# One attention unit in eight is transposed by VectorE blocks and a trip through DRAM instead of by TensorE

## The diff under test

- Unit 1 of every group is not transposed by TensorE. VectorE transposes it in blocks of 32x32, in one instruction, into the tile `blocks`. Four DMAs write this to the DRAM tensor `turned` (in runs of 128 B), and one DMA reads it back into `pT` in rows of 4 KB.
- `pT` holds the eight key tiles of one query tile in one run (`[P, PAIR, NT, P]`, before `[P, NT, PAIR, P]`).
- Of the 14 moves left in a group VectorE makes five and ScalarE nine. The orders of all engines are written anew, by groups of eight units.
- The row sums go through DRAM as well: four writes and one read for each batch of groups, where 16 small DMAs stood.
- The adjacency tiles are loaded straight into the mask buffers, and GpSimd makes each mask in two halves with a temporary of 512 columns.
- SyncE's order is new: the trips are set between its other transfers.

```diff
+SPILLED = 1
+DVE_HALVES = ((2, 1), (4, 0), (4, 1), (5, 0), (7, 1))
+def spilled(u):
+    return u % GROUP_UNITS == SPILLED
+def by_dve(u, half):
+    return (u % GROUP_UNITS, half) in DVE_HALVES
+TURNED = [(u, half) for u in range(UNITS) for half in range(2) if not spilled(u)]
+TURN = {turned: i for i, turned in enumerate(TURNED)}
...
-            pT = [sb(f"pT{i}", [P, NT, PAIR, P], units) for i in range(T_SLOTS)]
-        pT = pT[:4] + pT[-1:] + pT[4:-1]
+            pT = [sb(f"pT{i}", [P, PAIR, NT, P], units) for i in range(T_SLOTS)]
+        turned = nc.dram_tensor("turned", (HD, GH * NT, P), fp32, kind="Internal").ap()
+        sums = nc.dram_tensor("sums", (GH, HD, GH, NG, PAIR), fp32, kind="Internal").ap()
...
+            def spill_blocks(n):
+                sp.wait_ge(blocks_done, n + 1)
+                if n > 0:
+                    sp.wait_ge(fill_ld, DMA * n)
+                for b in range(GH):
+                    sp.dma_start(turned[:, :, HD * b:HD * (b + 1)],
+                                 blocks[HD * b:HD * (b + 1), :].rearrange("i (a j) -> i a j", j=HD)).then_inc(spill_st, DMA)
+            def fill_turned(n):
+                slot, s = turned_to(GROUP_UNITS * n + SPILLED)
+                sp.wait_ge(spill_st, DMA * GH * (n + 1))
...
+                else:
+                    sp.wait_ge(pv_done, n - 1)
+                sp.dma_start(pT[slot][:, s].rearrange("p k n -> p (k n)"),
+                             turned.rearrange("i (c k) n -> c i (k n)", c=GH)).then_inc(fill_ld, DMA)
...
-            def relay_sums(i):
...
-                for j in range(GH):
-                    for b in range(GH):
-                        sp.dma_start(r_block[i % 2][HD * j:HD * (j + 1), b, here],
-                                     rinv[i % 2][HD * b:HD * (b + 1), j, here]).then_inc(r_ld, DMA)
+            def write_sums(i):
...
+                for b in range(GH):
+                    sp.dma_start(sums[:, :, b, here].rearrange("j r g s -> r j (g s)"),
+                                 rinv[i % 2][HD * b:HD * (b + 1), :, here].rearrange("r j g s -> r j (g s)")).then_inc(r_st, DMA)
+            def read_sums(i):
...
+                sp.dma_start(r_block[i % 2][:, :, here].rearrange("p b g s -> p b (g s)"),
+                             sums[:, :, :, here].rearrange("j r b g s -> (j r) b (g s)")).then_inc(r_ld, DMA)
+            spill_and_fill(1)
             load_x_res(sp, 0, xr_ld)
-            relay_sums(0)
-            store(sp, 0, out_st)
+            spill_and_fill(2)
+            spill_and_fill(3)
+            write_sums(0)
+            read_sums(0)
+            spill_and_fill(4)
             for j in range(GH):
                 sp.wait_ge(qk_done, PAIR_UNITS + PAIR * (H - GH + j + 1))
                 if j == 0:
                     sp.wait_ge(late_lo, KC)
                 stack_q1(j)
+                if j == 0:
+                    spill_blocks(5)
+                if j == 1:
+                    fill_turned(5)
+            store(sp, 0, out_st)
+            spill_and_fill(6)
...
-            relay_sums(PAIRS - 1)
+            write_sums(PAIRS - 1)
+            spill_blocks(11)
+            read_sums(PAIRS - 1)
+            fill_turned(11)
...
-                nc.gpsimd.tensor_scalar(m[:], adj_t[:], 0.0, MASKED, ALU.is_le, ALU.mult).then_inc(m_part, 1)
...
+                for half in range(NHALF):
...
+                    nc.gpsimd.tensor_scalar(m_tmp[:], m[:, cols], 0.0, MASKED, ALU.is_le, ALU.mult).then_inc(m_part, 1)
...
+            def turn_probs(u):
+                n = u // GROUP_UNITS
+                dve.wait_ge(exp_done, u + 1)
+                if n > 0:
+                    dve.wait_ge(spill_st, DMA * GH * n)
+                nc.vector.transpose(blocks[:].rearrange("p (c k j) -> p c k j", c=GH, k=NT),
+                                    prob[u % P_SLOTS][:].rearrange("p (k c i) -> p c k i", c=GH, i=HD)).then_inc(blocks_done, 1)
...
+            for n in range(GROUPS):
+                u = GROUP_UNITS * n
+                turn_probs(u + SPILLED)
+                masked_max(u + 4)
+                masked_max(u + 5)
+                move_pt(u + 2, 1)
+                masked_max(u + 6)
+                masked_max(u + 7)
                 for i, (_, stop) in enumerate(BATCHES):
...
+                move_pt(u + 4, 0)
+                masked_max_of(u + 8)
+                if 0 < n <= BLOCKED:
+                    turn_blocks(n - 1)
+                move_pt(u + 4, 1)
+                if n > BLOCKED:
+                    move_o()
+                move_pt(u + 5, 0)
+                masked_max_of(u + 9)
+                masked_max_of(u + 10)
+                move_pt(u + 7, 1)
+                masked_max_of(u + 11)
...
             def wait_moved(units, half):
...
+                for dve, moved in ((True, moved_by_dve), (False, moved_by_act)):
+                    pe.wait_ge(moved, last_move(units, half, dve))
+                pe.wait_ge(fill_ld, DMA * ((units + GROUP_UNITS - 1 - SPILLED) // GROUP_UNITS))
...
+            for n in range(GROUPS):
+                u = GROUP_UNITS * n
+                scores(u + 3)
...
+                scores(u + 4)
+                turn_probs(u, 1)
...
+                    weigh_values(n - 1, 0)
+                scores(u + 5)
+                turn_probs(u + 2, 0)
+                turn_probs(u + 2, 1)
+                turn_probs(u + 3, 0)
+                scores(u + 6)
+                scores(u + 7)
...
+                scores_of(u + 8)
...
+                    weigh_values(n - 1, 1)
+                scores_of(u + 9)
...
+                scores_of(u + 10)
...
```

More of the change, by code:

```diff
@@ L98, in turned_to, with last_move, move_number @@
     return (t // PAIR * H + h) % T_SLOTS, s
[L101 to L152, removed]
+def spilled(u):
[4 more added lines that the diff above has]
+TURN = {turned: i for i, turned in enumerate(TURNED)}
+def last_move(units, half, dve):
+    done = [turned for turned in TURNED if turned[0] < units and turned[1] == half and by_dve(*turned) == dve]
+    return move_number(*done[-1])
+def move_number(u, half):
+    return sum(by_dve(*turned) == by_dve(u, half) for turned in TURNED[:TURN[u, half] + 1])
 def gnn_layer_kernel(nc, x, adj, Wq, bq, Wk, bk, Wv, bv, beta, out):
@@ L187, in gnn_layer_kernel @@
         rinv, r_block = ([sb(f"{n}{i}", [P, GH, NG, PAIR]) for i in range(2)] for n in ("rinv", "r_block"))
-        oT = [sb(f"oT{i}", [P, PAIR, P]) for i in range(2)]
+        m_tmp = sb("m_tmp", [P, CW])
+        oT = [m_tmp[:, PAIR * P * i:PAIR * P * (i + 1)].rearrange("p (s n) -> p s n", s=PAIR) for i in range(2)]
         o_sb = sb("o_sb", [P, NG, PAIR * P])
@@ L269, in gnn_layer_kernel @@
         v_copied, v_biased = sem("v_copied"), sem("v_biased")
-        adj_early_ld, adj_ld = sem("adj_early_ld"), sem("adj_ld")
+        adj_early_ld, adj_ld = sem("adj_early_ld"), [sem(f"adj_ld{i}") for i in range(PAIR)]
         m_set = sem("m_set")
@@ L276, in gnn_layer_kernel @@
         exp_done = sem("exp_done")
-        t_done = [sem(f"t_done{i}") for i in range(2)]
-        first_by_dve, first_by_act, second_moved = sem("first_by_dve"), sem("first_by_act"), sem("second_moved")
+        t_done = sem("t_done")
+        moved_by_dve, moved_by_act = sem("moved_by_dve"), sem("moved_by_act")
+        blocks_done, spill_st, fill_ld = sem("blocks_done"), sem("spill_st"), sem("fill_ld")
         pv_done = sem("pv_done")
         ri_done = sem("ri_done")
-        r_ld = sem("r_ld")
+        r_st, r_ld = sem("r_st"), sem("r_ld")
         o_done, o_scaled = sem("o_done"), sem("o_scaled")
@@ L356, in stack_k @@
                                  k_stage[c][HD * j:HD * (j + 1), a]).then_inc(st_k[c][j], DMA)
-            for c in range(KC):
+            for c in range(KC - 1):
                 sp.wait_ge(kq_lo, BLOCK_ORDER.index((K1, c)) + 1)
@@ L361, in _, with spill_and_fill @@
                     stack_k(c, j)
-            sp.wait_ge(kq_lo, BLOCK_ORDER.index((Q0, KC - 1)) + 1)
+            def spill_blocks(n):
[8 more added lines that the diff above has]
+                sp.wait_ge(spill_st, DMA * GH * (n + 1))
+                if n < 2:
+                    for j in range(GH):
+                        sp.wait_ge(st_k[0][j], STACKED)
+                else:
+                    sp.wait_ge(pv_done, n - 1)
+                sp.dma_start(pT[slot][:, s].rearrange("p k n -> p (k n)"),
+                             turned.rearrange("i (c k) n -> c i (k n)", c=GH)).then_inc(fill_ld, DMA)
+            def spill_and_fill(n):
+                spill_blocks(n)
+                fill_turned(n)
+            sp.wait_ge(kq_lo, EARLY_BLOCKS)
             for j in range(GH):
                 stack_q0(sp, KC - 1, j)
+            spill_blocks(0)
+            stack_k(KC - 1, 0)
+            stack_k(KC - 1, 1)
+            fill_turned(0)
+            stack_k(KC - 1, 2)
+            stack_k(KC - 1, 3)
             def stack_q1(j):
@@ L389, in _ @@
                 stack_q1(j)
+                if j == 0:
```

(207 more changed lines are left out.)

37 lines of the change are left out of this document (16 added, 21 removed).

## The computation

```python
h = jnp.maximum(_layernorm(x, axis=-1), 0.0)
q, k, v = (split_heads(h @ W + b) for W, b in ((Wq, bq), (Wk, bk), (Wv, bv)))
scores = jnp.einsum('bhqd,bhkd->bhqk', q, k) / jnp.sqrt(HD)
adj_e = adj[:, None, :, :]
scores = scores + beta * adj_e
scores = jnp.where(adj_e > 0, scores, -9000000000000000.0)
probs = jax.nn.softmax(scores, axis=-1)
out = jnp.einsum('bhqk,bhkd->bhqd', probs, v)
return x + out.transpose(0, 2, 1, 3).reshape(B, N, D)
```

## The kernel as it stood

| | |
|---|---|
| measured time, median of 3 runs | 234.06 us (233.76 to 234.16) |
| span of the profiled execution, slowest core | 232.2 us |
| cores | 231.0 to 232.2 us |
| TensorE busy | 225.9 us (97%) |
| VectorE busy | 195.2 us (84%) |
| ScalarE busy | 186.9 us (81%) |
| GpSimd busy | 100.1 us (43%) |
| DMA packets | 32567, 20.73 MB, of which 24662 under 512 B |
| chain that ended last, TensorE's share | 94%: transposes 38%, scores 19%, weighing 18% |

### One profiled run, no edit

One profiled execution on the slowest core, in us unless ns is written; L12 is line 12 of the kernel. 1 busy time (PEld: TensorE's weight loads), 2 busy tenths in 40 slices (PEclk: granted clock), 3 DMA queues, 4 the chain that ended last, 5 costly groups with the idle time before them and its releaser, 6 DMA issues.

```text
span 232.2 us, 5577 instructions; the slowest of 8 cores (231.0 to 232.2 us)
## 1 busy us (share of the span) xinstructions
PE 225.9 (97%) x2048; PEld 182.0 (78%) x2048; DVE 195.2 (84%) x352; ACT 186.9 (81%) x342; POOL 100.1 (43%) x91
## 2 busy tenths in 40 slices
PE   7799999999999999999999999999999999999994
PEld 7687899988877787778877787777877788777883
DVE  2779983659889998999989989899898998989952
ACT  2267320469999999999999999999999999999970
POOL 2123699971279208759700294992000001505060
PEclk9999999999999999999999999999999999999999
DMA  6994499989430200020337954002230000133011
GB/s 131 270 329 151 100 249 241 220 224 220 90 50 0 93 0 3 7 89 1 97 59 162 204 99 112 3 3 42 46 52 3 0 4 2 25 46 70 5 25 45
DMA packets 32567, 20.73 MB, mean 89 GB/s; under 512 B 24662, under 2 KB 28252, under 8 KB 32540
## 3 DMA queue, kind: packets, MB, share of 16 engines
q1 hardware_dynamic: 30572, 15.13, 29.0%
q0 software_dynamic: 1968, 5.25, 8.2%
HBM read 9.31 MB, written 1.57 MB: 47 GB/s over the span
## 4 chain that ended last, share of the span: by engine, by line
PE 94%; DMA 3%; SPq 1%; DVE 0%; issue 0%; ACT 0%; DVEq 0%
PE ps_t L955 38%; PE ps_s L929 19%; PE ps_o L979 18%; PE ps_s L883 7%; DMA w_raw<-in_L_gnn_Wk 3%; PE ps_o L883 3%; PE ps_t L912 3%; PE ps_o L912 3%; PE ps_s L991 2%; PE ps_s L895 1%; SPq L331 1%; PE ps_t L850 1%; DVE x_res L807 0%; PE ps_o L850 0%; ACT wk L515 0%
## 5 line engine op out<-in xcount | busy, mean ns | idle before, releaser
L747 DVE CUSTOM_DVE_ANT_0 prob<-ps_s,mask 128x1024 f32<-128x1024 f32 x96 | 115.3, 1213 | 5.7 <-PE ps_s L929 5.7
L575 ACT ACTIVATE prob<-prob,nmax 128x1024 f32<-128x1024 f32 x96 | 111.1, 1166 | 10.9 <-DVE nmax L747 10.9
L955 PEld LDWEIGHTS ps_t<-ident,prob 128*128 128x128 f32 x768 | 86.6, 141 | 15.8 <-ACT prob L575 8.2
L955 PE MATMUL ps_t<-ident,prob 128*128 128x128 f32 x768 | 97.0, 274 | 0.0
L587 ACT COPY pT<-ps_t 128x512 f32<-128x512 f32 x120 | 65.4, 591 | 7.8 <-PE ps_t L955 7.8
L929 PE MATMUL ps_s<-ks,qs 96*128 96x512 f32 x192 | 62.4, 425 | 0.0
L761 DVE COPY pT<-ps_t 128x512 f32<-128x512 f32 x72 | 49.7, 690 | 13.2 <-PE ps_t L955 10.7
L979 PE MATMUL ps_o<-pT,v 128*32 128x256 f32 x704 | 42.5, 382 | 0.1
L488 POOL TENSOR_SCALAR mask<-adj_t 128x1024 f32<-128x1024 f32 x6 | 21.8, 3640 | 34.7 <-DVE nmax L747 28.1
L979 PEld LDWEIGHTS ps_o<-pT,v 128*32 128x32 f32 x704 | 20.8, 109 | 19.2 <-issue 4.4
L929 PEld LDWEIGHTS ps_s<-ks,qs 96*128 96x128 f32 x192 | 30.8, 190 | 2.3
(11 more groups left out here) (75 smaller groups left out, 161.6 us busy)
## 6 DMA issues: line engine op xcount, KB each, us to landing
ks<-k_stage SPq DMA_DIRECT2D x36, 128.0 KB, 4.5
adj_t<-in_adj POOLq DMA_DIRECT2D x6, 512.0 KB, 3.8
qs<-xb SPq DMA_DIRECT2D x12, 192.0 KB, 3.7
qs<-xb POOLq DMA_DIRECT2D x24, 64.0 KB, 4.0
x_res<-in_x SPq DMA_DIRECT2D x36, 32.0 KB, 2.2
out<-x_res SPq DMA_DIRECT2D x36, 32.0 KB, 1.7
mask<-in_adj SPq DMA_DIRECT2D x2, 512.0 KB, 8.7
xb<-in_x SPq DMA_DIRECT2D x4, 192.0 KB, 3.6
```

What stands on the lines that cost most here:

```text
L575: nc.scalar.activation(p[:], p[:], ACT.Exp, bias=nmax[pair % 2][:, s, h:h + 1], scale=-1.0, accum_out=rsum[pair % 2][:, h % GH, h // GH, s ...
L747: nc.vector.tensor_tensor_reduce(out=prob[u % P_SLOTS][:], in0=ps_s[:, b:b + 2, :], in1=mask[t % (2 * PAIR)][:].rearrange("p (a n) -> p a ...
L955: last = nc.tensor.transpose(ps_t[T_BANK[u, half]][:, 0, P * k:P * (k + 1)], prob[u % P_SLOTS][:, cols], ident[:])
```

## Expected

TensorE narrowly bounds the loop: 14.76 - 0.83 = 13.9 us a group, ideally gaining 9.9 us; 0.3 us a group given back leaves some 6 us, and 0.5 us is added at the end: 228.5 us, range 223.5 to 235.5.

## Timing with the edit

New time over old: 1.2526, so slower.

The kernel went from 234.1 us to 292.74 us (292.53 to 294.18), a ratio of 1.2526 with the interval 1.2497 to 1.2556. It is 58.6 us slower; 228.5 us was forecast.

The account below looks back on a forecast made before the run.

Parts of the forecast that it names:

- The step that failed: Read of the turned unit from DRAM: priced by a 512 KB load at 3.8 us, within a trip of some 10.5 us.
- The slack: Each group's trip: some 10.5 us, asked for by the weighing after about 12.5 us; about nil in the last group.
- The second term too small: Trip's writes to DRAM in 128 B runs: about 3.3 us for 0.52 MB, plus 1.7 us to land.
- the stacking of queries: Query transfers at a DMA share of 0.94: may delay one trip; no time given.
- the end: Last group: slack for the trip about nil, so 0.5 us added.
- The relay of the row sums: The relay in the changed kernel: held to be off the path, no time given.
- the masks: Masks in the changed kernel: held to be off the path, no time given.
- The strongest opposite case: Trip takes 15 us, not 10.5: TensorE waits 2.5 us in 11 groups, about 252 us; chance of slower 0.19.
- VectorE's turn of 128x1024: Block turn added to VectorE in each group: estimated 1.27 us, after which VectorE needs 13.8 us a group.
- mutual waiting: Evenly loaded engines in each group wait for each other: 0.3 us a group given back from the gain.
- The forecast gain: Whole loop: ideally 12 x 0.83 = 9.9 us, leaving some 6 us after waits, less 0.5 us at the end.

Follow-up runs that it names:

- the fast read: Read of the turned unit made as four DMAs by rows (32 rows outermost) instead of one, against the kernel after the change: 257.09 us, ratio 1.1015.

## Review

### Why the prediction was wrong

**What the end hangs on.** The main cause of the 58.6 us is the read of the turned unit from DRAM. As one DMA with an outermost dimension of 4 it ran on 4 of 16 DMA engines (share 0.25) and took 10.2 us in the trip that was followed through the trace. Cut into four DMAs with 32 rows outermost, it took about 4.6 us and the kernel went from 292.7 to 257.1 us. Cut into four DMAs that kept the dimension of 4, the kernel stayed at 293.5 us. Writes in long rows took the 257.1 us on to 238.4 us, and with ten of the twelve trips left out it was 231.5 us.

**The step that failed.** The prediction took the read to be like a 512 KB load of the adjacency, 3.8 us. That load has 128 rows outermost; the read has 4 blocks outermost. The bytes and the long rows were alike, the number of engines was not. With 3.8 us for the read the trip, VectorE's turn included, was to take some 10.5 us, and the weighing was to ask for it after about 12.5 us. In the trip that was followed it took 17.2 us (127.00 to 144.18: 1.2 for the turn, 5.8 for the writes, 10.2 for the read), and the weighing was due after 13.7 us (at 140.70). The slack was 1.2 us larger than forecast and still too small: TensorE stood for 3.7 us. This read met other traffic, queries of the second half. A read that met nothing large took about 8 us; by an estimate from these numbers such a trip takes about 15 us and is late as well.

**The second term too small.** The writes in runs of 128 B were put at 5.0 us (3.3 + 1.7), scaled from stores that used a share of 0.42; they took 5.8 us in the trip that was followed. That alone still fits the slack. But they leave little room for anything else: with the fast read, runs of 4 KB instead of 128 B took the kernel from 257.1 to 238.4 us, and leaving out three trips of twelve (at the mask loads, at the stacking of queries, at the end) took it to 239.1 us. The prediction named the stacking and the end; it added 0.5 us for the end and nothing for the stacking. TensorE's wait for the queries was 9.6 us in one stall, and for the last trip 9.3 us. In SyncE's one queue the query transfers stand between a trip's writes and its read.

**Two terms put at nothing.** The relay of the row sums and the masks were held to be off the path. Without the trips they are: with ten of twelve left out, TensorE waited 3.7 us for the first trip and 1.1 us for VectorE in the loop, and for nothing else. With the trips they share SyncE's queue and the DMA engines. A read over 16 engines that began together with two mask loads took 11.1 us instead of about 4.6, and TensorE stood for 4.3 us. In the kernel after, SyncE waited until 187.28 for the write of the row sums and then sent the residual. A turned unit that was ready at 188.06 left at 194.58, and the residual itself came late to GpSimd and VectorE, for which TensorE stood for 4.2 us.

**The strongest opposite case.** A trip of 15 us and a time of about 252 us was named as the way to be slower. The mechanism was the right one, the chance of 0.19 too low, and the price too small. It counted 2.5 us for each of eleven groups, 27.5 us; the waits for trips were 38.9 us, of which 9.8 at the first and 9.3 at the last. It left out the 9.6 us for queries, the 4.2 us for VectorE and the clock. TensorE's waits were 52.7 us. Against the kernel with the trips left out (span 229.6 us, waits 3.7 + 1.1 us) the span grew by 60.9 us and the waits by 47.9 us. The other 13.0 us are, by an estimate from these numbers, work done at the half clock after each stall: the mean granted clock was 0.910 against 0.993. A weighing took 3.64 us at clock 0.50 and 1.93 us at 1.00; the stretch from a weighing to the next took 8.90 us after a stall and 6.56 us without one.

**What held.** VectorE's turn of 128x1024 was put at 1.27 us and took 1.24 us. The group was forecast at 13.9 us plus 0.3 us of mutual waiting and took 14.06 us where no trip held it up. With ten of the twelve trips left out the kernel took 231.5 us, 2.6 us less than before. The forecast gain was 5.6 us, since it counted twelve undisturbed groups and nothing at the start. There the first weighing waited 3.7 us for the first trip even with the fast read and began 2.3 us later than before (67.52 against 65.22); from that weighing to the last one in the loop it then took 149.6 us instead of 154.5 (67.52 to 217.15, and 65.22 to 219.74), a gain of 4.9 us.

**What stays open.** With fast read and long writes 6.9 us are left over the kernel without the trips (238.4 against 231.5); one wait of 6.1 us for the queries is seen in its profile. Both kernels without the trip of the stacking (with writes of 128 B) show no such wait, but no run took it away with long writes. A layout that is both correct and written in long rows was not tried.

### What to carry to other kernels

Before a DMA's time is taken from another of the same bytes, compare the outermost dimensions of the two and not only the length of the runs: here 4 against 128 made 10.2 us of 3.8. A transfer with a deadline has to be priced as it meets the others in its queue and on the engines, since its margin (2 us here, on paper) is smaller than one neighbour (a read that met two mask loads took 11.1 us instead of about 4.6). And when the bound engine loses its operand, count the stall and then the work that follows it at the lower clock.

### What the runs showed of the hardware

The two faults of the trip added up within the spread of the runs (35.6 or 36.0 us, 18.3 or 18.7 us), though both lie in one chain with a slack. Over twelve trips that is 3.0 us for a read that became some 3.4 to 5.6 us shorter (from about 8 or 10.2 to 4.6) and 1.6 us for writes that became 2.3 us shorter, so a microsecond of the trip did not count in full. Why they add up is not shown.

Small transfers behind the read over four engines waited for it. The writes of the row sums, 3 KB each, were sent from 179.45 on, just after a read (178.31). The last of them landed at 187.26, about when the read was over, though the DMA share was only 0.25 meanwhile:

```profile
180.76 6.50 DMA sums<-rinv
```

In the kernel after the longest such landing was 7.1 us. With the read over 16 engines it was 3.3 us, and with ten of the twelve trips left out 2.4 us.

Queries stacked by SyncE behind such a read landed late as well. The chain of the kernel after shows one of 192 KB, whose median is 4.8 us:

```profile
151.95 17.63 DMA qs<-xb
```

The read over four engines was issued at 150.07, just ahead of it, and two mask loads of 512 KB from GpSimd's queue came at 153.86. With the read over 16 engines the longest landing was 8.2 us. From 152 to 164 us all engines were busy (shares 0.91 to 1.07). What part of the 17.63 us is waiting behind the read on its four engines, and what the mask loads, no run separates.
